# Three loads on a second queue, low halves of the weights on VectorE, and another order in the first layer of a macaron block

## The chip, the cores and the metric

The kernel runs as one program on the 8 cores of one Trainium2 chip. Each core works alone on its share of the batch; there is no exchange between them. The metric is the device time of one execution in microseconds (us), taken on the slowest of the 8 cores. The engines are named TensorE (PE, with PEld for its weight loads), VectorE (DVE), ScalarE (ACT), GpSimd (POOL) and SyncE (SP).

## What is computed

The reference is a macaron block on 32 sequences of 256 tokens with 128 features: half a feed-forward, an attention with a second-order feature map, half a feed-forward, each behind a layer normalisation without affine terms.

```
def _mole(x, W, b, A, Bm, Rw):
    gates = softmax(x @ Rw)                      # 3 experts per token
    base = x @ W + b
    z = einsum('bsd,edr->ebsr', x, A)            # rank 8 per expert
    return base + (z * gates) @ Bm / 8
def ffn(x): return _mole(relu(_mole(x, W1, b1, A1, B1, R1)), W2, b2, A2, B2, R2)   # 128 -> 512 -> 128
x = x + 0.5 * ffn(layernorm(x))
x = x + attention(layernorm(x), Wq, Wk, Wv, Wo)  # 16 heads, causal, (1 + q.k/4 + (q.k)^2/32) weights, normalised
x = x + 0.5 * ffn(layernorm(x))
```

## The kernel before

Each core has 4 sequences (s = 0 to 3), each of two tiles of 128 tokens. All weights are loaded once and stay in SBUF. Float32 products are made from float16 pairs: a tensor w becomes a high half (w rounded to float16) and a low half (the rest), and a product is hi*hi + hi*lo + lo*hi. The high halves of the weights are made on ScalarE (`w1h`, `w2h`, `awh`; `w2` is the second layer with its adapters and gates, `aw` all attention weights). The low halves are `w1l`, `w2l`, `awl`, and `b1s`, `b2s` are stacks that hold both halves of the adapters.

There is no scheduler: every engine has its program written out by hand in one order, and semaphores hold it to the others. So an engine that waits at an instruction holds everything that is written behind it.

The first feed-forward (`ff1`) goes like this. Per sequence: `stats`, `mean_var`, `add_eps` (VectorE, L142, L149, L155), `rstd` (GpSimd, L275, a power of -1/2), `norm` (VectorE, L161), `xT` (TensorE, L298, transposes), `xT_hi` (ScalarE, L234) and `xT_lo` (VectorE, L169) for the two halves of the transposed input. `hidden` and `z1` are the products with W1 and with the adapters and gates. `gates(r)` (VectorE, L188 to L207) is a chain of eight small operations, with one exponential on ScalarE between them (L241); it ends in `zs_sb` at L207, which `zsT` on TensorE (L323) waits for. `adapters1` closes the hidden layer, `h_hi` (ScalarE, L255) and `h_lo` (VectorE, L213) split it, `second` is the product with W2, `adapters2` closes that, and `residual` adds it to x. Gates come in rounds: round 0 is sequences 0 and 1 of layer one, round 1 is sequence 0 of layer two with sequence 2 of layer one, round 2 sequence 1 with sequence 3, round 3 the rest. After that VectorE makes the statistics of attention for sequence 0 (L440, L447, and L450, `att_ve`).

In the kernel before, SP issues all loads in one queue (L837 to L847): x0, x1, first, stack1, second, x2, x3, stack2, attention. `first` holds the adapters and gates of layer one and W1. GpSimd makes `w2l` in two steps (L877, a scaled copy `w2_sc`, and L880, a subtraction) between the rstd of sequence 1 and that of sequence 2; then it fills constants for attention (L885 to L898, the largest is `vf` at L893) and makes `awl` in two steps (L902, L905).

## Time and profile before

| | |
|---|---|
| time, median of 3 runs | 104.36 us (104.04 to 111.71) |
| profiled execution, slowest core (core 0) | span 102.5 us |
| spans of the 8 cores | 100.5 to 102.5 us |
| busy share on core 0: PE, DVE, ACT, POOL | 87%, 75%, 59%, 44% |
| loads | 1.76 MB read, all within about the first 11 us |

The profile is of one execution. The span is from the first to the last instruction of a core; the time of that execution is not listed apart, and the median of the runs lies 1.86 us above the span. A busy share is an average over three stages with different limits, so it doesn't tell what the first stage waits for; the timeline of each engine does.

### The profile page before, as it was taken

To read this page: it belongs to the slowest core of one execution; us is meant where nothing else is said; L and a number is where in the kernel's file an instruction comes from. 1 tells how busy PE (TensorE), PEld (TensorE's weight loads), DVE (VectorE), ACT (ScalarE), POOL (GpSimd) and SP (SyncE) were. 2 spreads that over 40 slices of the span, in tenths; PEclk is the share of its full clock that TensorE was granted. 3 is DMA by queue.
4 is the path that set the end of the run, shared out by engine and by line. 5 is a ranking of instruction groups with operands and counts; after the bars stand their busy time and mean duration, and the time that the engine had idled before them with its cause. 6 is when DMAs were issued, how large, how long until landed. Compare 5 with 4: busy or idle time off the path is not lost.

```text
span 102.5 us, 2820 instructions; the slowest of 8 cores (100.5 to 102.5 us)
## 1 busy us (share of the span) xinstructions
PE 88.8 (87%) x1107; PEld 64.6 (63%) x1107; DVE 76.6 (75%) x254; ACT 60.7 (59%) x124; POOL 45.2 (44%) x75
## 2 busy tenths in 40 slices
PE   5949936999997857999999998998999999999850
PEld 1316725997985744567467775774656789799720
DVE  4766989678898998986655648589466599987861
ACT  6025425705816949786978688669994355276040
POOL 5524589996022137383472338447954110102000
PEclk9999999599999999999999999999999999999985
DMA  2996000000000000000000000000000000001004
GB/s 57 140 252 235 2 0 0 6 3 3 0 0 6 0 3 0 0 6 0 0 6 0 0 6 0 0 10 0 0 6 0 0 0 6 0 0 51 6 7 147
DMA packets 1821, 2.46 MB, mean 24 GB/s; under 512 B 208, under 2 KB 1328, under 8 KB 1808
## 3 DMA queue, kind: packets, MB, share of 16 engines
q1 hardware_dynamic: 1808, 2.28, 8.7%
q8 instruction: 9, 0.15, 0.6%
q14 instruction: 4, 0.03, 0.1%
HBM read 1.76 MB, written 0.52 MB: 22 GB/s over the span
## 4 chain that ended last, share of the span: by engine, by line
PE 41%; DVE 31%; ACT 8%; issue 6%; DMA 6%; POOL 3%; SPq 2%; DVEq 0%; ACTq 0%
PE psH L593 10%; PE psB L593 8%; DMA x_sb<-x 6%; PE psH L642 6%; DVE ff_hl L213 5%; PE psY L291 4%; PE psH L291 4%; ACT G L523 4%; DVE att_xn L456 3%; PE psT L593 3%; DVE ff_xn_sb L161 2%; PE psY L593 2%; DVE ff_zg L203 2%; POOL ff_rs L275 2%; DVE ff_zs_sb L204 2%
## 5 line engine op out<-in xcount | busy, mean ns | idle before, releaser
L582 POOL TENSOR_SCALAR_AFFINE_SELECT G<-G 128x512 f32<-128x512 f32 x32 | 20.4, 641 | 16.3 <-ACT G L523 15.6
L523 ACT ACTIVATE G<-psH 128x768 f32<-128x768 f32 x16 | 13.1, 818 | 3.2 <-PE psH L593 3.1
L593 PE MATMUL psB<-G,vf 128*32 128x256 f32 (+1 forms) x256 | 13.7, 332 | 0.4 <-POOL G L582 0.4
L523 ACT ACTIVATE G<-psY 128x768 f32<-128x768 f32 x16 | 13.2, 825 | 0.2 <-PE psY L593 0.2
L213 DVE SCALAR_TENSOR_TENSOR ff_hl<-psH,ff_hh 128x512 f16<-128x512 f32 x15 | 10.0, 682 | 1.1 <-ACT ff_hh L255 1.0
L593 PEld LDWEIGHTS psB<-G,vf 128*32 128x32 f32 x256 | 6.7, 109 | 5.7 <-issue 2.1
L275 POOL TENSOR_TENSOR ff_rs<-ff_ve,neg_half 128x2 f32<-128x2 f32 x8 | 6.1, 769 | 9.3 <-DVE ff_ve L155 9.3
L291 PE MATMUL psY<-w2l,ff_hh 128*128 128x155 f16 x56 | 10.0, 247 | 0.0
L291 PE MATMUL psY<-w2h,ff_hh 128*128 128x155 f16 x56 | 10.0, 247 | 0.0
L255 ACT ACTIVATE ff_hh<-psH 128x512 f16<-128x512 f32 x15 | 8.2, 598 | 2.9 <-PE psH L291 2.9
L642 PE MATMUL psH<-ident,qk 128*128 128x128 f16 x128 | 8.9, 219 | 0.3 <-DVE qk L468 0.3
L241 ACT ACTIVATE ff_ex<-ff_lg 128x12 f32<-128x12 f32 (+1 forms) x9 | 1.9, 213 | 11.0 <-DVE ff_lg L190 10.9
L642 PEld LDWEIGHTS psH<-ident,qk 128*128 128x128 f16 x128 | 7.6, 98 | 1.0 <-issue 0.4
L291 PE MATMUL psH<-ff_xh,w1h 128*128 128x256 f16 x30 | 7.8, 284 | 0.0
L291 PE MATMUL psH<-ff_xh,w1l 128*128 128x256 f16 x30 | 7.7, 282 | 0.0
L161 DVE TENSOR_SCALAR ff_xn_sb<-x_sb,ff_mv,ff_rs 128x128 f32<-128x128 f32 x16 | 6.1, 477 | 1.8 <-POOL ff_rs L275 1.7
L250 ACT ACTIVATE ff_zsT<-psB 96x256 f16<-96x256 f16 (+1 forms) x11 | 4.5, 434 | 4.3 <-PE psB L323 4.3
L291 PE MATMUL psY<-w2h,ff_hl 128*128 128x155 f16 x56 | 6.7, 247 | 0.0
L468 DVE TENSOR_TENSOR qk<-psH,qk 128x512 f16<-128x512 f32 x8 | 5.4, 682 | 1.4 <-ACT qk L547 1.4
L576 POOL TENSOR_TENSOR att_rs<-att_ve,neg_half 128x2 f32<-128x2 f32 x4 | 2.8, 701 | 8.0 <-DVE att_ve L450 7.9
L1193 PE MATMUL psH<-warm 128*128 128x512 f16 x11 | 5.1, 632 | 1.2 <-DVE warm L929 1.2
L291 PEld LDWEIGHTS psY<-w2h,ff_hh 128*128 128x128 f16 x56 | 5.9, 105 | 0.2 <-DVE ff_hl L213 0.2
(175 smaller groups left out, 238.1 us busy)
## 6 DMA issues: line engine op xcount, KB each, us to landing
x_sb<-x SPq DMA_DIRECT2D x4, 128.0 KB, 4.6
out_x<-x_sb SPq DMA_DIRECT2D x4, 128.0 KB, 1.7
aw_in<-attention SPq DMA_DIRECT2D x1, 384.0 KB, 6.3
second_in<-second SPq DMA_DIRECT2D x1, 310.0 KB, 6.4
first_in<-first SPq DMA_DIRECT2D x1, 269.5 KB, 4.5
stack_in<-stack SPq DMA_DIRECT2D x1, 192.0 KB, 5.5
stack_in<-stack SPq DMA_DIRECT2D x1, 48.0 KB, 5.9
```

What stands on the lines that cost most here:

```text
L161: last = e.tensor_scalar(self.xn_sb[:, s, t, :], self.x_tile(s, t), self.mv[:, s, t, 0:1], self.rs[:, s, t:t + 1], ALU.subtract, ALU.mult)
L213: e.scalar_tensor_tensor(out=self.hl[:, s, cs, :], in0=self.hidden_banks[s][k].rearrange("p (c n) -> p c n", n=LEN), scalar=0.0, in1=self. ...
L250: e.activation(place[:, seqs[0]:seqs[-1] + 1, :], ps, ACT.Copy).then_inc(self.zsT_sb, 1)
L255: e.activation(self.hh[:, s, 2 * k:2 * k + 2, :], self.hidden_banks[s][k].rearrange("p (c n) -> p c n", n=LEN), ACT.Relu).then_inc(self.h_ ...
L275: e.tensor_tensor(rs, ve, m.neg_half[:, 0:s1 - s0, :], ALU.pow).then_inc(self.rstd, s1 - s0)
L291: return e.matmul(out, lhsT, rhs, start=start, stop=stop, skip_group_check=True)
L468: e.tensor_tensor(m.qk[:, :, which, :, 1 + which, :], m.psQK[:, which, :, :, :], m.qk[:, :, which, :, 0, :], ALU.subtract).then_inc(self.q ...
L523: e.activation(m.G[:, k, :, 0:SW], m.psS[k % 2][:, :, 0:SW], ACT.Square, bias=1.0, scale=0.25 / (WS * WS)).then_inc(self.squares, 1)
L582: e.affine_select(out=g, in_=g, compare_op=ALU.is_ge, fill=0.0, base=0, pattern=[[0, SP], [1, P]], channel_multiplier=-1).then_inc(self.ma ...
L593: return e.matmul(out, lhsT, rhs, start=start, stop=stop, skip_group_check=True, **kw)
L642: last = e.transpose(m.psSt[:, u, t * P:(t + 1) * P], rows, m.ident16[:, :])
L1193: pe.matmul(m.psH[bank][:, 0, :], warm[:, 0:P], warm[:, :], start=True, stop=True, skip_group_check=True)
```

## The change

1. **Loads.** SP issues x0, x1, x2, second, x3, attention. ScalarE issues first, stack1 and stack2 at its start, ahead of its table load.
2. **Low halves.** `w2l` and `awl` are each made by one instruction on VectorE (`scalar_tensor_tensor`, source times 4 minus the high half) in place of two on GpSimd. `w1h` and `w1l` are made in two halves of 256 columns.
3. **GpSimd.** Its four rstd follow each other; its fills wait for `norm(3)` (`ff1.xn[3]`), and the fill of `vf` leaves out the columns that other code writes or nobody reads (1760 instead of 3072 per partition).
4. **Order in the first feed-forward** on VectorE, ScalarE and TensorE, as the diff and the rows below tell.

```
@@ sync
             load_x(0)
             load_x(1)
-            sp.dma_start(first_in[:, :], first).then_inc(first_there, 16)
-            sp.dma_start(stack1_in[:, :], stack1).then_inc(stack1_there, 16)
+            load_x(2)
             sp.dma_start(second_in[:, :, :], second).then_inc(second_there, 16)
-            load_x(2)
             load_x(3)
-            sp.dma_start(stack2_in[:, :], stack2).then_inc(stack2_there, 16)
@@ gpsimd
-            pool.wait_ge(second_there, 16)
-            pool.tensor_scalar(w2_sc[:, :, :], second_in[:, :, :], WS, None, ALU.mult).then_inc(w2_scaled, 1)
-            pool.wait_ge(w2_scaled, 1)
-            pool.wait_ge(w2_hi, 1)
-            pool.tensor_tensor(m.w2l[:, :, :], w2_sc[:, :, :], m.w2h[:, :, :], ALU.subtract).then_inc(w2_made, 1)
             f1.rstd(2, 3)
             f1.rstd(3, 4)
+            pool.wait_ge(ff1.xn[3], 1)
             pool.memset(m.ones_tri[:, :], 1.0).then_inc(att_prep, 1)
...
-            pool.memset(m.vf[:, :, :, :, :, :], 0.0).then_inc(att_prep, 1)
+            pool.memset(m.vf[:, :, :, :, :, :].rearrange("p a t u r c -> p (a t u) (r c)")[:, :, HD + 1:2 * SB], 0.0).then_inc(att_prep, 1)
...
-            pool.tensor_scalar(aw_sc[:, :], aw_in[:, :], WS, None, ALU.mult).then_inc(att_prep, 1)
-            pool.tensor_tensor(m.awl[:, :], aw_sc[:, :], m.awh[:, :], ALU.subtract).then_inc(att_prep, 1)
@@ vector
+            f1.norm(0)
             dve.wait_ge(first_there, 16)
             dve.tensor_scalar(m.arh[:, :], first_in[:, 0:ZW], WS * WS, None, ALU.mult).then_inc(ar_hi, 1)
-            f1.norm(0)
+            f1.norm(1)
             low_part(m.arl[:, :], m.arh[:, :], first_in[:, 0:ZW], WS * WS, ar_hi, ar_made)
-            f1.norm(1)
-            low_part(m.w1l[:, :], m.w1h[:, :], first_in[:, ZW:], WS, w1_hi, w1_made)
+            w1_low(0)
             f1.xT_lo(0)
+            w1_low(1)
+            f1.xT_lo(1)
             f1.stats(2)
-            f1.xT_lo(1)
+            f1.gates(0, between=[(f1.mean_var, 2), (f1.add_eps, 2, 3)])
+            stack_low(stack1_in, m.b1s, 0, b1_hi, b1_made)
             f1.stats(3)
-            f1.gates(0, between=[(f1.mean_var, 2), (f1.mean_var, 3)])
-            f1.add_eps(2, 4)
-            stack_low(stack1_in, m.b1s, 0, b1_hi, b1_made)
+            f1.mean_var(3)
+            f1.add_eps(3, 4)
+            low_part(m.w2l[:, :, :], m.w2h[:, :, :], second_in[:, :, :], WS, w2_hi, w2_made)
+            f1.h_lo(0, 0)
             stack_low(stack2_in, m.b2s, 1, b2_hi, b2_made)
+            f1.h_lo(0, 1)
             f1.norm(2)
             f1.norm(3)
-            f1.h_lo(0, 0)
-            f1.h_lo(0, 1)
+            f1.h_lo(1, 0)
             f1.xT_lo(2)
-            f1.h_lo(1, 0)
+            low_part(m.awl[:, :], m.awh[:, :], aw_in[:, :], WS, aw_hi, aw_made)
             f1.gates(1, between=[(f1.h_lo, 1, 1)])
@@ scalar
+            act.dma_start(first_in[:, :], first).then_inc(first_there, 16)
+            act.dma_start(stack1_in[:, :], stack1).then_inc(stack1_there, 16)
+            act.dma_start(stack2_in[:, :], stack2).then_inc(stack2_there, 16)
...
             f1.h_hi(0, 1)
+            f1.h_hi(1, 0)
             f1.xT_hi(2)
-            f1.h_hi(1, 0)
             f1.h_hi(1, 1)
             act.wait_ge(att_there, 16)
             act.activation(m.awh[:, :], aw_in[:, :], ACT.Copy, scale=WS).then_inc(aw_hi, 1)
@@ tensor
-            f1.xT(2)
             pe.wait_ge(w2_made, 1)
-            f1.second(0)
+            f1.second(0, (0,))
+            f1.xT(2)
+            f1.second(0, (1,))
```

VectorE between the first gates and the second, before (`b1s` and `b2s` are the low halves in the stacks, `ff_hl` is h_lo, `ff_xl` is xT_lo, `ff_mx` opens a chain of gates):

```order
L155 TENSOR_SCALAR ff_ve<-ff_mv 128x4
L941 SCALAR_TENSOR_TENSOR b1s<-stack_in,row_scale,b1s 32x512
L941 SCALAR_TENSOR_TENSOR b2s<-stack_in,row_scale,b2s 32x128
L161 TENSOR_SCALAR ff_xn_sb<-x_sb,ff_mv,ff_rs 128x128 x4
L213 SCALAR_TENSOR_TENSOR ff_hl<-psH,ff_hh 128x512 x2
L169 TENSOR_TENSOR ff_xl<-psT,ff_xh 128x512
L213 SCALAR_TENSOR_TENSOR ff_hl<-psH,ff_hh 128x512
L188 TENSOR_REDUCE ff_mx<-psY 128x4
```

The same stretch of VectorE now:

```order
L924 SCALAR_TENSOR_TENSOR b1s<-stack_in,row_scale,b1s 32x512
L142 BN_STATS ff_bn<-x_sb 128x6 x2
L149 BN_AGGR ff_mv<-ff_bn 128x2 x2
L155 TENSOR_SCALAR ff_ve<-ff_mv 128x2
L924 SCALAR_TENSOR_TENSOR w2l<-second_in,w2h 128x620
L213 SCALAR_TENSOR_TENSOR ff_hl<-psH,ff_hh 128x512
L924 SCALAR_TENSOR_TENSOR b2s<-stack_in,row_scale,b2s 32x128
L213 SCALAR_TENSOR_TENSOR ff_hl<-psH,ff_hh 128x512
L161 TENSOR_SCALAR ff_xn_sb<-x_sb,ff_mv,ff_rs 128x128 x4
L213 SCALAR_TENSOR_TENSOR ff_hl<-psH,ff_hh 128x512
L169 TENSOR_TENSOR ff_xl<-psT,ff_xh 128x512
L924 SCALAR_TENSOR_TENSOR awl<-aw_in,awh 128x768
```

Two h_lo, the statistics of sequence 3 and `w2l` now stand ahead of the norms of sequences 2 and 3, and `awl` stands ahead of the second gates.

ScalarE in the same stretch, as a difference (`ff_zsT` is zsT's copy, `ff_hh` is h_hi, `ff_xh` is xT_hi):

```order
 L250 ACTIVATE ff_zsT<-psB 96x512
-L255 ACTIVATE ff_hh<-psH 128x512 x2
+L1088 ACTIVATE b2s<-stack_in,row_scale 96x128
+L255 ACTIVATE ff_hh<-psH 128x512 x3
 L234 ACTIVATE ff_xh<-psT 128x512
-L255 ACTIVATE ff_hh<-psH 128x512 x2
-L1099 ACTIVATE awh<-aw_in 128x768
+L255 ACTIVATE ff_hh<-psH 128x512
+L1095 ACTIVATE awh<-aw_in 128x768
```

One h_hi moved ahead of xT_hi of sequences 2 and 3; one h_hi and then `awh` still stand behind it.

## Rows read from the trace of the kernel before

**Rows 1.** Cores: span and mean granted TensorE clock of two cores.

```profile
core 0: 102.5 us, clock 0.968
core 1: 100.5 us, clock 0.994
```

**Rows 2.** Timeline of VectorE on core 1: start us, duration us, instruction, [idle before].

```profile
4.71 0.17 DVE L155 TENSOR_SCALAR ff_ve<-ff_mv 128x2 f32<-128x2 f32 x1
...
6.16 0.60 DVE L161 TENSOR_SCALAR ff_xn_sb<-x_sb,ff_mv,ff_rs 128x128 f32<-128x128 f32 x2
...
9.57 0.17 DVE L188 TENSOR_REDUCE ff_mx<-psY 128x4 f32<-128x12 f32 x1
...
11.23 1.30 DVE L207 TENSOR_TENSOR ff_zs_sb<-ff_zg,ff_zs_sb 128x96 f16<-128x96 f32 x1
...
13.75 1.29 DVE L161 TENSOR_SCALAR ff_xn_sb<-x_sb,ff_mv,ff_rs 128x128 f32<-128x128 f32 x4
...
17.42 0.17 DVE L188 TENSOR_REDUCE ff_mx<-psY 128x4 f32<-128x12 f32 x1
...
17.90 0.69 DVE L213 SCALAR_TENSOR_TENSOR ff_hl<-psH,ff_hh 128x512 f16<-128x512 f32 x1
...
19.57 0.87 DVE L207 TENSOR_TENSOR ff_zs_sb<-ff_zg,ff_zs_sb 128x96 f16<-128x96 f32 x1
...
22.09 1.58 DVE L207 TENSOR_TENSOR ff_zs_sb<-ff_zg,ff_zs_sb 128x96 f16<-128x96 f32 x1
...
26.23 0.17 DVE L450 TENSOR_SCALAR att_ve<-att_mv 128x2 f32<-128x2 f32 x1
```

**Rows 3.** Timeline of GpSimd on core 1.

```profile
4.96 0.73 POOL L275 TENSOR_TENSOR ff_rs<-ff_ve,neg_half 128x2 f32<-128x2 f32 x1 [0.17 <-DVE ff_ve L155]
...
10.95 1.47 POOL L880 TENSOR_TENSOR w2l<-w_sc,w2h 128x620 f16<-128x620 f32 x1 [1.44 <-ACT w2h L1089]
...
19.51 2.14 POOL L902 TENSOR_SCALAR aw_sc<-aw_in 128x768 f32<-128x768 f32 x1
21.73 1.82 POOL L905 TENSOR_TENSOR awl<-aw_sc,awh 128x768 f16<-128x768 f32 x1
```

**Rows 4.** Timeline of ScalarE on core 1.

```profile
14.26 1.09 ACT L255 ACTIVATE ff_hh<-psH 128x512 f16<-128x512 f32 x2 [0.56 <-PE psH L291]
15.56 0.60 ACT L234 ACTIVATE ff_xh<-psT 128x512 f16<-128x512 f32 x1 [0.21 <-PE psT L298]
...
17.01 0.86 ACT L1099 ACTIVATE awh<-aw_in 128x768 f16<-128x768 f32 x1
```

**Rows 5.** Timeline of TensorE on core 1, the transposes of round 2.

```profile
23.71 0.42 PE L323 MATMUL psB<-ident,ff_zs_sb 128*96 128x128 f16 x4 [1.59 <-DVE ff_zs_sb L207]
```

**Rows 6.** Timeline of VectorE on core 0.

```profile
5.02 0.17 DVE L155 TENSOR_SCALAR ff_ve<-ff_mv 128x2 f32<-128x2 f32 x1
6.18 0.18 DVE L954 TENSOR_SCALAR arh<-first_in 128x27 f16<-128x27 f32 x1 [0.99 <-DMA first_in<-first]
...
6.88 0.60 DVE L161 TENSOR_SCALAR ff_xn_sb<-x_sb,ff_mv,ff_rs 128x128 f32<-128x128 f32 x2
...
10.66 0.17 DVE L188 TENSOR_REDUCE ff_mx<-psY 128x4 f32<-128x12 f32 x1
...
28.05 0.17 DVE L450 TENSOR_SCALAR att_ve<-att_mv 128x2 f32<-128x2 f32 x1
```

**Rows 7.** Timeline of VectorE on core 7.

```profile
7.06 0.60 DVE L161 TENSOR_SCALAR ff_xn_sb<-x_sb,ff_mv,ff_rs 128x128 f32<-128x128 f32 x2
...
9.67 0.17 DVE L188 TENSOR_REDUCE ff_mx<-psY 128x4 f32<-128x12 f32 x1
```

**Rows 8.** Windows of core 0: stretch, its length, busy us (count), PEclk, DMA share, GB/s.

```profile
5.12:7.68 2.56, 1.24 (x5) 0.44 (x4) 1.57 (x8) 0.63 (x1) 0.70 (x1) 1.00 1.02 252
...
12.70:17.30 4.60, 1.86 (x16) 1.40 (x17) 4.14 (x9) 1.68 (x3) 4.25 (x7) 1.00 0.00 0
17.30:20.60 3.30, 3.30 (x32) 3.29 (x30) 2.19 (x4) 2.30 (x4) 3.24 (x6) 0.52 0.02 5
```

More of the change, by code:

```diff
@@ L743, in program @@
         second_in = sb("second_in", [P, HC, YW], F32)
-        w2_sc = sb("w2_sc", [P, HC, YW], F32)
         stack1_in = sb("stack1_in", [SK, HID], F32)
@@ L755, in program @@
         m.neg_half = sb("neg_half", [P, 2, ST], F32)
-        aw_sc = sb("aw_sc", [P, AW], F32)
         m.awh, m.awl = sb("awh", [P, AW], F16), sb("awl", [P, AW], F16)
@@ L802, in program @@
         aw_hi = sem("aw_hi")
-        w2_scaled = sem("w2_scaled")
+        aw_made = sem("aw_made")
         warm_made = sem("warm_made")
@@ L898, in _ @@
             pool.memset(m.vl[:, :, :, :, HD:HD + 1], 0.0).then_inc(att_prep, 1)
-            pool.wait_ge(att_there, 16)
-            pool.tensor_scalar(aw_sc[:, :], aw_in[:, :], WS, None, ALU.mult).then_inc(att_prep, 1)
-            pool.wait_ge(att_prep, 10)
-            pool.wait_ge(aw_hi, 1)
-            pool.tensor_tensor(m.awl[:, :], aw_sc[:, :], m.awh[:, :], ALU.subtract).then_inc(att_prep, 1)
             a.rstd(0)
@@ L923, in _ @@
             f2.residual(0)
-        ATT_PREP = 11
+        ATT_PREP = 9
         @block.vector
@@ L937, in _, with low_part, w1_low @@
                     dve.memset(ff.zs_sb[:, :, :, :, k, ER:ER + 1].rearrange("p r t i c -> p (r t i) c"), 1.0).then_inc(pads, 1)
-            def low_part(lo, hi, src, scale, hi_made, made):
-                dve.wait_ge(hi_made, 1)
+            def low_part(lo, hi, src, scale, hi_made, made, step=1):
+                dve.wait_ge(hi_made, step)
                 dve.scalar_tensor_tensor(out=lo, in0=src, scalar=scale, in1=hi, op0=ALU.mult, op1=ALU.subtract).then_inc(made, 1)
+            def w1_low(half):
+                cols = slice(half * HID // 2, (half + 1) * HID // 2)
+                low_part(m.w1l[:, cols], m.w1h[:, cols], first_in[:, ZW:][:, cols], WS, w1_hi, w1_made, half + 1)
             def stack_low(src, stack, layer, hi_made, made):
@@ L1080, in _ @@
             act.wait_ge(first_there, 16)
-            act.activation(m.w1h[:, :], first_in[:, ZW:], ACT.Copy, scale=WS).then_inc(w1_hi, 1)
+            act.activation(m.w1h[:, 0:HID // 2], first_in[:, ZW:ZW + HID // 2], ACT.Copy, scale=WS).then_inc(w1_hi, 1)
             f1.xT_hi(0)
+            act.activation(m.w1h[:, HID // 2:], first_in[:, ZW + HID // 2:], ACT.Copy, scale=WS).then_inc(w1_hi, 1)
             f1.xT_hi(1)
@@ L1089, in _ @@
             act.activation(m.w2h[:, :, :], second_in[:, :, :], ACT.Copy, scale=WS).then_inc(w2_hi, 1)
+            f1.zsT(0)
             act.wait_ge(stack2_there, 16)
             act.activation(m.b2s[:, :], stack2_in[:, :], ACT.Identity, scale=row_scale[:, 1:2]).then_inc(b2_hi, 1)
-            f1.zsT(0)
             f1.h_hi(0, 0)
             f1.h_hi(0, 1)
+            f1.h_hi(1, 0)
             f1.xT_hi(2)
-            f1.h_hi(1, 0)
             f1.h_hi(1, 1)
@@ L1209, in _ @@
             f1.z1(1)
+            pe.wait_ge(w1_made, 2)
             f1.hidden(0, 1)
@@ L1218, in _ @@
                     f1.adapters1(s, k)
+            pe.wait_ge(w2_made, 1)
+            f1.second(0, (0,))
             f1.xT(2)
-            pe.wait_ge(w2_made, 1)
-            f1.second(0)
+            f1.second(0, (1,))
             f1.z1(2)
@@ L1242, in _ @@
             pe.wait_ge(att_prep, ATT_PREP)
+            pe.wait_ge(aw_made, 1)
             a.project(0, 0, 0, False)
```

## The prediction

> **What bounds the kernel now.** I read the cores first [rows 1]: core 0 sets the time with a span of 102.5 us, and core 1 runs the same program in 100.5. Then I read the timeline of VectorE on both cores for two marks: the first operation of the first gates (L188, I call it G) and the variance of attention's first sequence (L450, I call it A). On core 1 G is at 9.57 and A at 26.23 [rows 2], on core 0 at 10.66 and 28.05 [rows 6]. From A to the end of the span it is 74.3 us on core 1 (100.5 - 26.23) and 74.5 on core 0 (102.5 - 28.05). So the two cores differ before A and hardly after it: all that a core loses in the first feed-forward it keeps to the end. The change touches only what stands before A, so its worth is the shift of A on the slowest core. A is G plus a stretch of 16.66 us on core 1 and 17.39 on core 0. The median of the runs is 1.86 us above the profiled span, and I carry that along unchanged.
>
> Before G there are two waits. VectorE can't normalise before `first` is there, since `arh` stands in front of the norms: on core 0 it sat idle for 0.99 us until 6.18 [rows 6], long after the variance of sequence 1 at 5.02. And from the end of the norm of sequence 1 to G it takes 2.81 us on core 1 (6.76 to 9.57), 3.18 on core 0 (7.48 to 10.66) and only 2.01 on core 7 (7.66 to 9.67) [rows 2, 6, 7].
>
> Between G and A, VectorE is stopped by GpSimd. The last operation of a gate chain, L207, took 1.30, 0.87 and 1.58 us in the three rounds of core 1 [rows 2], each time beside a long GpSimd operation on SBUF: `w2l`, `aw_sc`, `awl` [rows 3]. In the first round, L207 ended at 12.53, just as `w2l` did at 12.42. Unhindered I take 0.26 for it, an estimate from its 96 columns beside the 0.60 of two norms of 128. TensorE paid for the third of these stops with 1.59 us of waiting [rows 5].
>
> **The change part by part.** All on core 1, in us after G.
>
> *The three stops go.* With `w2l` and `awl` off GpSimd and the fills behind norm(3), nothing long runs on it beside the three chains. That is 1.04 + 0.61 + 1.32 = 2.97 us of VectorE. What remains on GpSimd is the power of sequence 2 (0.73 [rows 3]), which now starts inside the first chain. It can stop one small operation for 0 to 0.7; I take 0, since the chain's early operations read PSUM.
>
> *What comes onto VectorE.* A `scalar_tensor_tensor` of 512 columns took 0.69 [rows 2], of which about 0.09 overlaps the next; by columns `w2l` (620) costs 0.71 and `awl` (768) 0.87. The statistics of sequence 3, which filled a wait before G, now stand behind the first gates, with mean and variance by themselves: about 0.9. Together 2.5 us, so VectorE alone would gain 0.5. But two waits are new, and I follow the chain.
>
> - The chain of gates ends at 1.92 (1.66 + 0.26) instead of 2.96. From its end over zsT, its copy and adapters1 to the first h_hi it took 1.73 (12.53 to 14.26 [rows 2, 4]); now h_hi starts at 3.66 and h_lo can start at 4.28. VectorE has until then b1s, stats(3), its variance and `w2l`, which end at about 4.1. They are hidden, with 0.2 to spare.
> - h_lo, b2s, h_lo and the norms of sequences 2 and 3 follow: 0.60 + 0.25 + 0.60 + 1.04, so the norms end at 6.8. Before they ended at 5.47 (13.75 + 1.29 - 9.57 [rows 2]). This is the core of the matter: the norms lose 1.3 us against G, although they run faster.
> - ScalarE could start xT_hi 0.52 after the norms (15.04 to 15.56 [rows 2, 4]), now at 7.36. Behind it stand h_hi(1,1) and `awh`. Before `awh` started 1.45 behind xT_hi with two h_hi between (15.56 to 17.01 [rows 4]); with one of them, 0.48 less, it starts at 8.33 and ends at 9.19. VectorE has finished xT_lo at 8.6 and waits 0.6 for it: **`awl` is a new wait**, and behind it stand the second gates, h_lo(1,1) and all of round 2. The second gates start at 9.22 + 0.87 = 10.1, before at 7.85 (17.42 - 9.57).
> - From the second gates h_lo(1,1) ended 1.17 later (18.59 [rows 2]). TensorE then needed until 22.12 (23.71 - 1.59 [rows 5]) for second(1), z1(3), two hidden, zsT, a third hidden, and the adapters, that is 3.53, and was ready for zsT(2). Now: 10.1 + 1.17 + 3.53 = 14.8. VectorE is ready for it at 10.1 + 6.25 - 0.61 - 1.32 = 14.4, the 6.25 being the way from the second gates to the end of the third chain (17.42 to 23.67). So **TensorE, no longer VectorE, is the later one**, and the gain of the last two stops goes into the wait for `awh`.
> - From zsT(2) to A it was 2.52 (23.71 to 26.23). A is now at G + 17.3.
>
> So the stretch is 17.3, against 16.66 on core 1 and 17.39 on core 0: 0.65 lost on the one, 0.1 gained on the other. If the wait for `awh` didn't exist it would be 16.7; with the power's full stop 18.0.
>
> *The start.* On core 0 the variance of sequence 1 starts at 5.02 [rows 6]; on core 1 the power starts 0.25 behind and takes 0.73 [rows 2, 3], and 0.08 later the norm can start, 6.1, ending at 6.7 instead of 7.48. Against that, `first` (269 KB) now travels beside x0 and x1. At the 252 GB/s of the full stretch [rows 8] it takes 1.07 us of the engines' time, so x1 is later by 0 to 1.07; I take 0.4, a little under the middle, as x0 lands ahead of most of it. The norm ends at 7.1. stats(2) no longer stands in front of xT_lo(1), where core 0 waited for x2, so I take core 1's 2.81 to G: 9.9 instead of 10.66, a gain of 0.75. On core 1, by the same steps, 5.77 + 0.60 + 0.4 + 2.81 = 9.6: no gain, its `first` came early. `second` now lands behind x2 (128 KB, half a microsecond more); `w2h` waits for the exponential anyhow. The three issues on ScalarE delay its table load and `ident16`, which TensorE needs only at the first transposes; hidden. The two halves of `w1h` and `w1l` cost 0.1 more and let hidden start with the first half; even.
>
> The Trainium skill ("DMA: Bandwidth & Descriptors", Issuing engines are not separate DMA queues) says that DMAs issued by several engines interleave on the same 16 DMA engines, and that this saves only issue time. By it the second queue brings no bandwidth, which is the high end of the 0 to 1.07; the DMA share of 1.02 at 252 GB/s with one queue [rows 8] agrees that there is none to be had.
>
> *Sum.* Core 0: 9.9 + 17.3 = 27.2 against 28.05, so -0.85 and a span of 101.65. Core 1: 9.6 + 17.3 = 26.9, a span of 101.2, slower than before but not the slowest. 104.36 - 0.85 = **103.5 us**. The cores come closer together, and the slowest gains less than 1%.
>
> **The rivals.**
>
> 1. *The stretch is shorter, and the start fast.* For it: core 7 took 2.01 from norm to G, 0.8 less than core 1, and TensorE's pause before those products now shrinks. If also `awh` is there in time (0.6), the time is 103.5 - 0.8 - 0.6 = 102.1, with x1 undelayed 101.7. Against it: the order on ScalarE is fixed, and two of the three cores shown took 2.81 and more.
>
> 2. *The clock falls, slower than before.* On core 0 TensorE was busy for 1.86 of 4.60 us before 17.30, and then the granted clock was 0.52 for 3.3 us with TensorE busy throughout [rows 8]. In the new order TensorE has pauses from G + 2 to G + 11: before adapters1, before each part of second(0), and before the last products of second(1). If a core drops to half clock there, its 3.3 us hold 1.65 us of work, and the other 1.65 lie in front of zsT(2), where TensorE is the later one: 103.5 + 1.65 = 105.2. It decides once the pauses around xT(2) on any of eight cores are as long as core 0's were. Against it: second(0, (0,)) was put into one of the pauses.
>
> 3. *The second queue takes from x what it gives to first.* x1 is later by the full 1.07, and the time is 103.5 + 0.67 = 104.2: no change.
>
> **How the numbers follow.** My forecast 0.45, rival 1 0.20, rival 2 0.13, rival 3 0.22. A measurement of this kernel tells about 2%, 2.09 us, from no change: faster means under 102.3, slower over 106.4. Faster takes most of rival 1: 0.17. Slower takes rival 2 together with a late x1 or the power's stop (105.2 + 0.67 + 0.7): 0.08. The rest 0.75. The range: 101.8, almost down to rival 1 with all its terms, to 105.5, over rival 2.
>
> **What would show it.** In the profile after: L207 at about 0.26 to 0.35 in all three rounds; from the first L188 to L450 about 17.3; a wait of VectorE of about 0.6 at `awl` for `awh`; the norms of sequences 2 and 3 ending 6.8 after G; TensorE without a wait for L207 in round 2; cores within 1 us of each other. A stretch of 16.5 or less would mean that the wait at `awl` isn't there; one over 18 a halved clock or a stop by the powers. G on the slowest core under 9.2 would prove the start worth more than I take, over 10.4 that x1 pays for `first`. The prediction fails if A doesn't carry over to the end any more.

## The result, and the profile after

| | |
|---|---|
| time after, median of 4 runs | 106.03 us (105.87 to 106.44) |
| time before, beside it on the same chip, median of 4 | 104.57 us |
| ratio after / before | 1.0144, 95% interval 1.0101 to 1.0188 |
| profiled execution after, slowest core (core 0) | 106.18 us, span 104.4 us |
| spans of the 8 cores | 102.3 to 104.4 us |

The change made the kernel 1.4% slower, 2.5 us above the forecast of 103.5 and 0.5 above the upper end of the range. One of the four runs before (111.71 us) had one die in a slower state, and the ratios in this text leave such runs out, so a ratio need not be the quotient of the two medians beside it. Core 0 again sets the time:

```profile
core 0: 104.4 us, clock 0.992
core 1: 104.2 us, clock 0.963
...
core 4: 103.0 us, clock 0.972
```

The timeline of VectorE on core 0, which answers to [rows 6] and [rows 2]:

```profile
4.12 0.49 DVE L142 BATCH_NORM_STATS2 ff_bn<-x_sb 128x6 f32<-128x128 f32 x2 [1.16 <-DMA x_sb<-x]
...
4.92 0.17 DVE L155 TENSOR_SCALAR ff_ve<-ff_mv 128x2 f32<-128x2 f32 x1
7.03 0.48 DVE L142 BATCH_NORM_STATS2 ff_bn<-x_sb 128x6 f32<-128x128 f32 x2 [1.94 <-DMA x_sb<-x]
...
7.83 0.17 DVE L155 TENSOR_SCALAR ff_ve<-ff_mv 128x2 f32<-128x2 f32 x1
...
8.42 0.17 DVE L943 TENSOR_SCALAR arh<-first_in 128x27 f16<-128x27 f32 x1
8.84 0.60 DVE L161 TENSOR_SCALAR ff_xn_sb<-x_sb,ff_mv,ff_rs 128x128 f32<-128x128 f32 x2 [0.24 <-POOL ff_rs L275]
...
12.25 0.17 DVE L188 TENSOR_REDUCE ff_mx<-psY 128x4 f32<-128x12 f32 x1 [0.79 <-PE psY L291]
...
13.92 0.26 DVE L207 TENSOR_TENSOR ff_zs_sb<-ff_zg,ff_zs_sb 128x96 f16<-128x96 f32 x1
...
17.11 0.69 DVE L213 SCALAR_TENSOR_TENSOR ff_hl<-psH,ff_hh 128x512 f16<-128x512 f32 x1 [0.45 <-ACT ff_hh L255]
...
18.81 1.10 DVE L161 TENSOR_SCALAR ff_xn_sb<-x_sb,ff_mv,ff_rs 128x128 f32<-128x128 f32 x4
...
21.08 0.69 DVE L169 TENSOR_TENSOR ff_xl<-psT,ff_xh 128x512 f16<-128x512 f32 x1 [0.56 <-ACT ff_xh L234]
22.30 0.96 DVE L924 SCALAR_TENSOR_TENSOR awl<-aw_in,awh 128x768 f16<-128x768 f32 x1 [0.53 <-ACT awh L1095]
...
25.12 0.26 DVE L207 TENSOR_TENSOR ff_zs_sb<-ff_zg,ff_zs_sb 128x96 f16<-128x96 f32 x1
...
27.01 0.26 DVE L207 TENSOR_TENSOR ff_zs_sb<-ff_zg,ff_zs_sb 128x96 f16<-128x96 f32 x1
...
29.84 0.17 DVE L450 TENSOR_SCALAR att_ve<-att_mv 128x2 f32<-128x2 f32 x1
```

Read it in three pieces.

*Before G.* The variance of sequence 1 stood at 5.02 before [rows 6] and stands at 7.83 now. VectorE sits idle 1.16 us for x0 and then 1.94 us for x1. `arh` doesn't wait any more. G is at 12.25, not at 10.66.

*From G to A.* 29.84 - 12.25 = 17.59 us, before 17.39. All three L207 take 0.26 us. Before it was 1.30, 0.87 and 1.58 on core 1 [rows 2], but on core 0 itself only the first was stopped:

```profile
12.32 1.30 DVE L207 TENSOR_TENSOR ff_zs_sb<-ff_zg,ff_zs_sb 128x96 f16<-128x96 f32 x1
...
23.05 0.26 DVE L207 TENSOR_TENSOR ff_zs_sb<-ff_zg,ff_zs_sb 128x96 f16<-128x96 f32 x1
...
25.23 0.26 DVE L207 TENSOR_TENSOR ff_zs_sb<-ff_zg,ff_zs_sb 128x96 f16<-128x96 f32 x1
```

There `aw_sc` (20.90 to 23.04) and `awl` (23.12 to 24.81) ran on GpSimd without meeting an L207; only an L203 beside `awl` took 0.54 instead of 0.26. So most of what the prediction takes off for the second and third stop was not there to be gained on the core that sets the time. That core lost its time before in another way: its four norms took 1.95 us where core 1 needed 1.29, and its granted clock was 0.52 for 3.3 us [rows 8].

In the changed kernel the norms of sequences 2 and 3 end at 19.91, that is G + 7.66. Then come 0.56 of waiting for xT_hi and 0.53 for `awh`.

*From A on.* 104.4 - 29.84 = 74.6 us, before 74.5. On the eight cores this tail is 74.2 to 74.6 us, in this run and in every experiment below (once 74.7). So the loss of 1.9 us in the span of core 0 is 1.6 before G, 0.2 between G and A and 0.1 behind A.

The timeline of ScalarE on core 0 shows the issues and the fate of `first`:

```profile
0.80 0.40 ACTq L1070 DMA_DIRECT2D first_in<-first  x1
1.23 0.46 ACTq L1071 DMA_DIRECT2D stack_in<-stack  x1
...
4.29 0.42 ACT L1076 ACTIVATE w1h<-first_in 128x256 f16<-128x256 f32 x1 [0.48 <-DMA first_in<-first]
...
16.48 1.57 ACT L255 ACTIVATE ff_hh<-psH 128x512 f16<-128x512 f32 x3 [0.27 <-PE psH L291]
20.45 0.60 ACT L234 ACTIVATE ff_xh<-psT 128x512 f16<-128x512 f32 x1 [2.40 <-PE psT L298]
...
21.42 0.85 ACT L1095 ACTIVATE awh<-aw_in 128x768 f16<-128x768 f32 x1
```

`first` was there at 4.29 for `w1h`, 1.9 us before it had been there for `arh` in [rows 6] (6.18). The gain that the change was to bring came, and it is useless: on VectorE the statistics of x1 stand ahead of the first norm, and nothing that reads `first` is of use before that norm. No run moves the first norm ahead of the statistics of x1, so what that would have given is not known. The issues to landing, in the DMA view of core 0 (KB each, median us to landing):

```profile
x_sb<-x SPq DMA_DIRECT2D x4, 128.0 KB, 5.8
...
stack_in<-stack ACTq DMA_DIRECT2D x1, 192.0 KB, 5.6
...
first_in<-first ACTq DMA_DIRECT2D x1, 269.5 KB, 3.5
```

Before, the rows of x and `first` on core 0 were

```profile
x_sb<-x SPq DMA_DIRECT2D x4, 128.0 KB, 4.6
...
first_in<-first SPq DMA_DIRECT2D x1, 269.5 KB, 4.5
```

From issue to landing `first` gained a microsecond, and the x tiles lost 1.2 in their median. The trace also has the time of each of the sixteen completions of a load, and these tell which loads travel together. In the median of the eight cores the last completion of x0 was at 4.40 us and that of `first` at 4.63, that of x1 at 6.20 and that of `stack1` at 6.43. Before, x0 and x1 stood alone at the head of the one queue and were complete at 3.00 and 3.88. So x0 did not land ahead of `first` but with it, and x1 landed with `stack1`: each x tile took as long as the longer rows beside it. On core 0 thirteen of the sixteen completions of x1 were there by 5.1 us, and the last two came at 7.0. The middle one was 1.2 us later than before, the last one 2.8.

And in windows, core 0 after, the columns as in [rows 8]:

```profile
2.20:5.20 3.00, 3.00 (x9) 0.95 (x7) 1.26 (x9) 2.01 (x3) 0.85 (x6) 1.00 1.11 268
5.20:7.80 2.60, 0.51 (x2) 0.00 (x0) 0.73 (x4) 0.00 (x0) 0.68 (x1) 1.00 0.67 162
```

In the first window the DMA engines are full (share 1.11), with x0, x1, `first` and `stack1` on their way. In the second TensorE is busy for 0.51 of 2.60 us: it has run out of warming products and waits. The timeline of TensorE on core 0 says for how long, and at what pace it then works:

```profile
8.65 0.66 PE L298 MATMUL psT<-ident,ff_xn_sb 128*128 128x128 f32 x2 [2.94 <-DVE ff_xn_sb L161]
...
10.40 0.42 PE L291 MATMUL psH<-ff_xh,w1h 128*128 128x256 f16 x1
...
13.50 0.42 PE L291 MATMUL psH<-ff_xh,w1l 128*128 128x256 f16 x1
...
14.24 0.27 PE L291 MATMUL psH<-ff_xh,w1h 128*128 128x256 f16 x1
...
14.90 0.39 PE L323 MATMUL psB<-ident,ff_zs_sb 128*96 128x128 f16 x4
```

The pause is 2.94 us. (On core 0 before it was 1.32, on core 1 0.61.) The products of 256 columns behind it took 0.42 us each, one every 0.21; from 14.24 they took 0.27, one every 0.11. 256 columns in 0.21 us is the lower of TensorE's two levels, 1.2 GHz, and in 0.11 the upper, 2.4. The column PEclk doesn't show it on core 0. The records of the clock in this core's trace begin at 13.89 us, and where there is none the column reads 1.00, so here the durations have to be read.

The lower level was there in the kernel before as well: on core 0 and core 1 the first products took 0.42 us, and those of 0.27 began at 10.6 us on both, that is at G on core 0 and 1.0 behind it on core 1. New is how long it lasts behind G, to 1.7 us on core 0 and 2.9 on core 1. On core 1 the column shows it:

```profile
9.60:11.58 1.98, 1.98 (x21) 1.41 (x20) 1.09 (x5) 0.94 (x2) 0.00 (x0) 0.50 0.00 0
12.00:15.00 3.00, 3.00 (x19) 2.25 (x18) 2.80 (x14) 0.81 (x2) 0.69 (x1) 0.59 0.01 3
```

On core 1 the upper level came back only near the end of the second window, G is at 11.58 and zsT at 14.84, 3.26 us behind G. Core 4, whose products took 0.42 until 10.4 and 0.27 from 11.8 on, so that it was at the upper level from G on, needed 2.08 (11.62 to 13.70). It is the core at the upper pace in what follows. The difference is 1.2 us, and it is all of the difference between the stretches of these cores, 18.21 and 17.07.

### The profile page after: what moved, and what is told of

Same layout as the page of the kernel before. It is cut to its first block, busy times and chain, and to the rows that moved or that the text cites. A ratio compares the mean times of both kernels' runs of the same rounds, so it can differ in the third digit from the quotient of the medians.

```text
span 104.4 us, 2819 instructions; the slowest of 8 cores (102.3 to 104.4 us)
## 1 busy us (share of the span) xinstructions
PE 88.3 (85%) x1107; PEld 63.5 (61%) x1107; DVE 76.6 (73%) x258; ACT 60.8 (58%) x125; POOL 37.1 (36%) x71
## 4 chain that ended last, share of the span: by engine, by line
PE 46%; DVE 29%; ACT 9%; DMA 6%; issue 5%; POOL 1%; SPq 0%; ACTq 0%
PE psH L291 10%; PE psH L593 10%; PE psB L593 8%; DVE ff_hl L213 7%; PE psH L642 6%; DMA x_sb<-x 6%; ACT G L523 4%; DVE att_xn L456 3%; DVE ff_xn_sb L161 3%; PE psT L593 2%; PE psY L593 2%; PE psY L291 2%; ACT ff_hh L255 2%; PE psB L323 1%; ACT ff_xh L234 1%
## 5 line engine op out<-in xcount | busy, mean ns | idle before, releaser
L213 DVE SCALAR_TENSOR_TENSOR ff_hl<-psH,ff_hh 128x512 f16<-128x512 f32 x15 | 10.1, 683 | 1.2 <-ACT ff_hh L255 1.2
L291 PE MATMUL psY<-w2h,ff_hh 128*128 128x155 f16 x56 | 9.0, 231 | 0.1
L291 PE MATMUL psY<-w2l,ff_hh 128*128 128x155 f16 x56 | 9.0, 231 | 0.0
L291 PE MATMUL psH<-ff_xh,w1h 128*128 128x256 f16 x30 | 8.3, 299 | 0.0
L291 PE MATMUL psH<-ff_xh,w1l 128*128 128x256 f16 x30 | 8.3, 297 | 0.0
L241 ACT ACTIVATE ff_ex<-ff_lg 128x12 f32<-128x12 f32 (+1 forms) x9 | 1.9, 214 | 10.2 <-DVE ff_lg L190 10.2
L291 PE MATMUL psY<-w2h,ff_hl 128*128 128x155 f16 x56 | 6.2, 232 | 0.7 <-DVE ff_hl L213 0.7
L234 ACT ACTIVATE ff_xh<-psT 128x256 f16<-128x256 f32 (+1 forms) x4 | 2.0, 489 | 7.9 <-PE psT L298 7.9
L576 POOL TENSOR_TENSOR att_rs<-att_ve,neg_half 128x2 f32<-128x2 f32 x4 | 2.8, 694 | 10.6 <-DVE att_ve L450 10.5
L161 DVE TENSOR_SCALAR ff_xn_sb<-x_sb,ff_mv,ff_rs 128x128 f32<-128x128 f32 x16 | 5.3, 379 | 1.6 <-POOL ff_rs L275 1.6
L142 DVE BATCH_NORM_STATS2 ff_bn<-x_sb 128x6 f32<-128x128 f32 x16 | 3.9, 283 | 3.2 <-DMA x_sb<-x 3.1
```

The source lines that it names most:

```text
L142: last = e.bn_stats(self.bn[:, s, t, :], self.x_tile(s, t))
L161: last = e.tensor_scalar(self.xn_sb[:, s, t, :], self.x_tile(s, t), self.mv[:, s, t, 0:1], self.rs[:, s, t:t + 1], ALU.subtract, ALU.mult)
L213: e.scalar_tensor_tensor(out=self.hl[:, s, cs, :], in0=self.hidden_banks[s][k].rearrange("p (c n) -> p c n", n=LEN), scalar=0.0, in1=self. ...
L291: return e.matmul(out, lhsT, rhs, start=start, stop=stop, skip_group_check=True)
```

## The experiments

Mark G, mark A and the tail are used as in the prediction. The variance of sequence 1 (second L155 of VectorE) is the mark for x1's arrival: its median over the eight cores was 4.8 us before (4.5 to 5.1) and 7.0 after (6.2 to 7.8). The kernels ran on three chips, each beside the kernel before: the loads of before, the new loads alone, `awh` ahead and norms first on one (before 104.16 us there, median of 19), the two ways to split the second queue, more warming products and both undone on another (104.66, 19), and the last four of this section on a third (104.34, 7). Between chips the ratios are compared, not the times.

**Loads of before in the changed kernel.** On SP the order of before, nothing on ScalarE:

```diff
             load_x(0)
             load_x(1)
-            load_x(2)
+            sp.dma_start(first_in[:, :], first).then_inc(first_there, 16)
+            sp.dma_start(stack1_in[:, :], stack1).then_inc(stack1_there, 16)
             sp.dma_start(second_in[:, :, :], second).then_inc(second_there, 16)
+            load_x(2)
             load_x(3)
+            sp.dma_start(stack2_in[:, :], stack2).then_inc(stack2_there, 16)
```

> The changed kernel with the loads of before: all on SP's queue, in the order x0, x1, first, stack1, second, x2, x3, stack2, attention. Everything else is as changed. Theory P (the second queue takes from x what it gives to first: on the changed core 0, x1 landed 2.8 us later than before, and that is what the first gates are late by): the norm of sequence 1 ends near 6.9 us, the first gates (G, first L188) start near 9.7 to 10.2 on the slowest core instead of 12.25, the way from G to attention's first variance (A, L450) stays at 17 to 18, and the time is 103.9 us, between 103.3 and 104.6. Rival O (the new order costs the time): G hardly moves and the time stays at 105.5 or more.

Measured: 103.61 us, ratio 0.9962 [0.9927, 0.9997]. The variance of sequence 1 is back at 5.1 (median), G between 8.9 and 10.3, the stretch 17.04 to 17.64. The loads cost 1.8 points of the ratio (1.0144 to 0.9962), more than the whole loss; the rest of the change makes the kernel faster by 0.4%, with an interval that just leaves out no change. On TensorE the products before G took 0.42 us on two cores only, and from G to zsT it was 2.05 to 2.08 on all eight (2.08 to 3.26 in the changed kernel). The stretch is 17.04 to 17.07 on four cores; on the other four, with 17.21 to 17.64, the granted clock fell to 0.50 somewhere between G + 3 and G + 9.

**New loads alone, in the kernel before.** The same edit the other way round.

> The kernel before with only the loads of the change: ScalarE issues first, stack1 and stack2, SP issues x0, x1, x2, second, x3, attention. Theory P: x1 lands near 5.4 to 7 us as in the changed kernel, G is as late as there (10 to 12), the way from G to A stays at 16.7, so the slowest core has A near 28.9 and the time is 105.1 us (104.7 to 105.6), slower than before by 0.5. Rival O: the loads are harmless, 104.6 or less.

Measured: 105.68 us, ratio 1.0227 [1.0160, 1.0295]. The variance of sequence 1 is at 7.3, G at 10.9 to 12.8, the stretch as before (16.65, core 0 17.37). The loss is in the loads, whatever stands behind them; it is 2.3%, with an interval that takes in the 1.8 points that it costs in the changed kernel.

**Only first on the second queue.** `stack1` behind x2 and `stack2` behind x3, on SP:

```diff
             load_x(2)
+            sp.dma_start(stack1_in[:, :], stack1).then_inc(stack1_there, 16)
             sp.dma_start(second_in[:, :, :], second).then_inc(second_there, 16)
             load_x(3)
+            sp.dma_start(stack2_in[:, :], stack2).then_inc(stack2_there, 16)
@@ scalar
             act.dma_start(first_in[:, :], first).then_inc(first_there, 16)
-            act.dma_start(stack1_in[:, :], stack1).then_inc(stack1_there, 16)
-            act.dma_start(stack2_in[:, :], stack2).then_inc(stack2_there, 16)
```

> The changed kernel with only first on ScalarE's queue; stack1 goes on SP's queue behind x2, stack2 behind x3. In the changed kernel the rows of x1 travel beside those of stack1 and stack2. If it is the bytes on the other queue that hold x1 up, x1 then has the engines to itself after first, near 4 us, and lands at about 5.0 on the median core instead of 6.2; G is 1.2 us earlier and the time is 104.9 us (104.5 to 105.3). Rival: first alone does the harm, x1 at 6 and 105.8.

Measured: 104.90 us, ratio 1.0026 [0.9982, 1.0069]. The variance of sequence 1 is at 5.9, 1.1 later than before, and the other half of the 2.2 belonged to what stood behind `first` on ScalarE's queue. By the completions (medians), x0 and `first` are there at 4.20 and 4.48, again together, and x1, with nothing beside it, at 4.97 instead of 6.20. So the delay of x1 that is left is that of x0, passed on. VectorE on core 0:

```profile
4.52 0.49 DVE L142 BATCH_NORM_STATS2 ff_bn<-x_sb 128x6 f32<-128x128 f32 x2 [1.57 <-DMA x_sb<-x]
...
5.40 0.48 DVE L142 BATCH_NORM_STATS2 ff_bn<-x_sb 128x6 f32<-128x128 f32 x2
```

x1 no longer makes it wait; x0 does, 1.57 us. (With the loads of before, core 0 began these at 2.90 and 4.08.)

**First in two pieces.** The same bytes on the same queue, but rows of 1132 and 1024 bytes instead of 2156, and who reads `first` waits for both:

```diff
-            act.dma_start(first_in[:, :], first).then_inc(first_there, 16)
+            act.dma_start(first_in[:, 0:283], first[:, 0:283]).then_inc(first_there, 16)
+            act.dma_start(first_in[:, 283:], first[:, 283:]).then_inc(first_there, 16)
```

> The changed kernel with first loaded in two halves of columns on ScalarE's queue (rows of 1132 and 1024 bytes per partition instead of 2156). In the changed kernel a row of x has 1024 bytes. If the 16 engines take turns between the two queues row by row (theory R, shares by rows), x gets about half instead of a third of the bytes while both queues are full, so x0 and x1 land some 0.3 to 0.5 us earlier (x1 on the median core at 5.8 instead of 6.2) and the time is 105.7 us or less. Rival B (shares by bytes, or a delay of the second queue as such): x1 as in the changed kernel, 106.0.

Measured: 104.59 us, ratio 0.9896 [0.9806, 0.9986]. (The quotient of the two medians is 0.999. By either number the kernel is faster than the changed one with its 1.0144.) The variance of sequence 1 is at 6.3, 0.8 earlier than with whole rows. The completions tell why (medians): x0 is there at 4.06 with the first piece at 4.15, x1 at 5.43 with the second piece at 5.69, and `stack1` at 7.61 with x2 at 7.53. So x1 now travels beside the second piece, and `stack1`, which travelled beside x1 in the changed kernel, beside x2. In each of the kernels with two queues the loads of the two went in step, one for one, whatever their bytes; so of two queues that take turns, the one with rows of 2 KB carries more than the one with rows of 1 KB. The edit has a second effect: ScalarE's third and fourth issue come 0.5 us later (`stack1` at 1.72 instead of 1.23). That is still 2.3 us before x0 is complete, so it is not likely to be the cause, but no run here sets the two apart.

**More warming products.** `WARM_UPS` from 10 to 15 in the changed kernel, so that TensorE has less of a pause while x1 is late.

> The changed kernel with 15 instead of 10 warm-up products on TensorE, which last until about 7.8 us at the lower clock and so cover its pause before the first transposes (2.94 us on core 0). If part of the loss is TensorE's clock (after the late x1 its first products ran at the lower level on most cores, 2.81 us from norm to G against 1.82 on core 6, and the hidden products behind G held up zsT by 0.6), G comes up to 0.8 us earlier against the norm of sequence 1 and the way from G to A falls to 17.07 on all cores: 105.0 us. Rival: the clock is not part of it, or the warm-ups themselves are in the way, 106.0.

Measured: 104.50 us, ratio 0.9967 [0.9922, 1.0011]. The variance of sequence 1 is as late as in the changed kernel (6.9), yet 1.8 points of the ratio are back, as many as the loads of before give. TensorE on core 0:

```profile
7.64 0.41 PE L298 MATMUL psT<-ident,ff_xn_sb 128*128 128x128 f32 x2
...
8.97 0.27 PE L291 MATMUL psH<-ff_xh,w1h 128*128 128x256 f16 x1
```

The warming products end at 7.50, so there is hardly a pause ahead of the transposes, the products of 256 columns take 0.27, and from the end of the second norm to G it is 1.79 us (8.42 to 10.21) instead of 2.81. The stretch is 17.04 to 17.07 on six cores and 17.66 on two, where the granted clock fell to 0.50 at G + 9. So the late x1 costs twice: by itself, and by the pace of TensorE behind the pause that it makes. The first part is not bought back: A on the slowest core of the profiled executions is at 28.48, against 29.84 in the changed kernel and 27.38 with the loads of before. By these, the warming products give back about half of what the loads cost.

**awh ahead of xT_hi(2).**

```diff
-            f1.xT_hi(2)
-            f1.h_hi(1, 1)
             act.wait_ge(att_there, 16)
             act.activation(m.awh[:, :], aw_in[:, :], ACT.Copy, scale=WS).then_inc(aw_hi, 1)
+            f1.xT_hi(2)
+            f1.h_hi(1, 1)
```

> The changed kernel with the high half of attention's weights (awh) made on ScalarE ahead of xT_hi of sequences 2 and 3 instead of behind h_hi(1,1). ScalarE sat idle for 2.4 us there. If VectorE's wait for awh (0.53 us before awl) is a bound, as the prediction had it, the way from G to A gets 0.5 shorter and the time is 105.5 us. Rival: TensorE or the chain of norms bounds it anyway, 106.0.

Measured: 105.32 us, ratio 1.0138 [1.0102, 1.0174]. VectorE on core 0 shows `awl` without the wait of 0.53:

```profile
20.67 0.69 DVE L169 TENSOR_TENSOR ff_xl<-psT,ff_xh 128x512 f16<-128x512 f32 x1 [0.56 <-ACT ff_xh L234]
21.28 0.95 DVE L924 SCALAR_TENSOR_TENSOR awl<-aw_in,awh 128x768 f16<-128x768 f32 x1
```

The shortest stretch of a core is 16.44 instead of 17.07, and the span of the slowest core 103.3 instead of 104.4; but the ratio hardly moved, 1.0138 beside 1.0144. (The quotients of the medians are 1.011 and 1.014.) The wait was real and worth 0.6 us after G in the trace. That the time got shorter by as much is not shown, and why the ratio doesn't follow is open.

**Norms first.** The norms of sequences 2 and 3 ahead of both h_lo, the transposes and xT_hi ahead to match:

```diff
             low_part(m.w2l[:, :, :], m.w2h[:, :, :], second_in[:, :, :], WS, w2_hi, w2_made)
+            f1.norm(2)
+            f1.norm(3)
             f1.h_lo(0, 0)
...
             f1.h_lo(0, 1)
-            f1.norm(2)
-            f1.norm(3)
-            f1.h_lo(1, 0)
             f1.xT_lo(2)
+            f1.h_lo(1, 0)
@@ scalar
-            f1.h_hi(1, 0)
             f1.xT_hi(2)
+            f1.h_hi(1, 0)
@@ tensor
-            pe.wait_ge(w2_made, 1)
-            f1.second(0, (0,))
             f1.xT(2)
-            f1.second(0, (1,))
+            pe.wait_ge(w2_made, 1)
+            f1.second(0)
```

> The changed kernel with the order of before in one place: on VectorE the norms of sequences 2 and 3 directly behind w2l and ahead of the h_lo of sequence 0, xT_lo ahead of h_lo(1,0), on ScalarE xT_hi ahead of h_hi(1,0), on TensorE xT(2) ahead of second(0) in one piece. If the later norms are what the new order costs (they ended 7.7 us behind G instead of 5.5), awl starts about 1.3 us earlier and the time is 104.8 us (104.5 to 105.3). Rival: the h_lo and second(0) that now come later take their place as the bound, 106.0 or more.

Measured: 104.23 us, ratio 1.0014 [0.9973, 1.0056]. The stretch is 16.01 or 16.02 on all eight cores. VectorE on core 0, with G at 11.10:

```profile
15.43 1.28 DVE L161 TENSOR_SCALAR ff_xn_sb<-x_sb,ff_mv,ff_rs 128x128 f32<-128x128 f32 x4
...
19.57 0.96 DVE L924 SCALAR_TENSOR_TENSOR awl<-aw_in,awh 128x768 f16<-128x768 f32 x1
20.45 0.16 DVE L188 TENSOR_REDUCE ff_mx<-psY 128x4 f32<-128x12 f32 x1
...
27.12 0.17 DVE L450 TENSOR_SCALAR att_ve<-att_mv 128x2 f32<-128x2 f32 x1
```

The norms end at G + 5.6, there is no wait at xT_lo nor at `awl`, and the second gates start at G + 9.35, before at 7.85, in the changed kernel on the core at the upper pace at 10.4. This part of item 4 of the change cost 1.1 us of stretch at least, and 2.2 where TensorE was slow; it was the second loss, and it hid the gain of the three short L207 (16.02 now, 16.66 before on core 1). The run changes the order on three engines at once, so what each of them gives by itself is not shown.

**Both undone.** Norms first, and the loads of before.

> The changed kernel with both undone: the loads of before, and the norms of sequences 2 and 3 ahead of the h_lo as in the last set. What is left of the change: low halves on VectorE, the fills behind the norms, norm(0) ahead of the wait for first. If the two costs add up, G is near 9 to 10.3 and the way from G to A 16.0 on all cores, so A is at 26.3 or earlier on the slowest core and the time is 1.1 to 1.5 us under that of the run with the old loads alone: 102.4 us (102.0 to 102.9), ratio to before about 0.983. Rival: the gains overlap, 103.3 or more.

Measured: 102.25 us, ratio 0.9750 [0.9689, 0.9812], with G at 8.7 to 10.2 and the stretch at 15.99 to 16.25. If the two costs add, the loads take 0.018 off the 1.0144 and the norms 0.013, which makes 0.983. That is just above this interval; the same program again, on the third chip, has it inside:

> The same program as in the run with the old loads and the norms first, beside the three that vary it. Theory (the two costs of the change add, and without both of them the rest of the change is a gain): about 102.3 us again, ratio about 0.98. Rival (the 0.975 was a good draw of four runs): 103 or more, ratio over 0.985.

Measured: 102.36 us, ratio 0.9797 [0.9741, 0.9853].

**The same with 13 warming products**, and **with the norm of sequence 1 ahead of `arh`** besides.

> Old loads, norms first, and 13 warming products in place of 10, so that TensorE's pause ahead of the transposes of sequence 1 is short. Theory (the lower clock behind that pause costs 0.5 to 1 us before the first gates on the cores that show it): G at 8.3 to 9.3 on all cores, about 101.6 us. Rival (the longer warming delays the transposes of sequence 0, and with x1 early only some cores had the lower clock, not the slowest): G as before, 102.3 us.

> As the one before (old loads, norms first, 13 warming products), and VectorE does the norm of sequence 1 ahead of arh, so that it no longer waits for first there. Theory (that wait, 0.70 us on core 0, stands ahead of the transposes of sequence 1, whose product stands ahead of the gates): G earlier by 0.3 to 0.7, about 101.2 us. Rival (G is bound by w1h and w1l, which need first anyway): the same as without it.

Measured: 101.95 us, ratio 0.9759 [0.9705, 0.9813], and 101.92 us, ratio 0.9746 [0.9678, 0.9814]. The first gains 0.4 us on its neighbour, about half of what was expected and with intervals that overlap; G is at 8.5 to 9.5, where it was at 8.5 to 10.2. The second gains nothing more: G is at 8.9 to 9.65, though its norm no longer waits. On core 5, the latest, the norm of sequence 0 ended at 5.34, and its transposes started at 6.78, behind the last of the 13 warming products: these now hold up what they were to help. The result is the rival's; that `first` binds G there is not shown. These two have the shortest times of the study, 2.4 and 2.5% under the kernel before; the ratio of the first run of both undone, 0.9750 on another chip, is no higher.

**Fills early.** As the kernel with both undone, but GpSimd's fills don't wait for norm(3):

```diff
-            pool.wait_ge(ff1.xn[3], 1)
```

> Old loads, norms first, and GpSimd's fills for attention don't wait for norm(3), so they run beside the first gates. Theory (a long GpSimd operation beside VectorE's SBUF operations stretches them, as L207 in the kernel before): the first L207 or the norms take longer (L207 0.8 to 1.6 us instead of 0.26), and the rstd of sequence 3 comes later behind the fills; A minus G 16.6 to 18 instead of 16.0, about 103.5 us. Rival (fills only write, and a write alone doesn't hold VectorE up): L207 0.26, and A minus G 16.0 to 16.3, 102.3 us.

Measured: 103.22 us, ratio 0.9877 [0.9819, 0.9935], 0.9 us slower than without. VectorE and GpSimd on core 0:

```profile
13.53 1.96 DVE L161 TENSOR_SCALAR ff_xn_sb<-x_sb,ff_mv,ff_rs 128x128 f32<-128x128 f32 x4
```

```profile
12.99 1.18 POOL L275 TENSOR_TENSOR ff_rs<-ff_ve,neg_half 128x2 f32<-128x2 f32 x1 [2.27 <-DVE ff_ve L155]
14.11 0.31 POOL L876 MEMSET ones_tri<- 128x256 f16 x1
14.36 0.99 POOL L878 MEMSET qk<- 128x512 f16 x2
```

The four norms take 1.96 us instead of 1.27: one of them starts at 14.20 and ends at 15.43, just behind the two fills of `qk`. On all eight cores it is 1.96, and the stretch is 16.7 instead of 16.0 on four. It is 17.0 on two and 17.6 and 18.1 on the last two, and on these four cores the granted clock fell to 0.50 behind G, on core 0 from 14.6 to 21.5 us, which the fills needn't have caused. L207 stays at 0.26, as no fill stands beside it. So the waiting of the fills in the changed kernel was a part that paid.

The Trainium skill ("SBUF — State Buffer", SBUF: two separate sides) says that VectorE and GpSimd share one pair of ports as an exclusive lock, not as a split of bandwidth, that a VectorE operation with two SBUF inputs needs it only against a GpSimd operation that reads SBUF, and that the one that starts first holds it for its whole instruction. The first and third L207 of core 1 before agree: they ended 0.11 us behind `w2l` and behind `awl`. The second ended 1.2 us before `aw_sc` did (20.44 and 21.65), which a lock for the whole instruction doesn't explain. That all three fell to 0.26 when the long operations left GpSimd agrees again. Whether the norm that ended behind the fills, which only write, waited for the same lock, no run here shows.

## Why the prediction was wrong, step by step

**The step that failed: "so x1 is later by 0 to 1.07; I take 0.4, a little under the middle, as x0 lands ahead of most of it".** x1 was later by 2.8 us on core 0 (the variance at 7.83 instead of 5.02) and by 2.2 in the median. Three things were wrong in it. The bound counted `first` alone, but `stack1` (192 KB) stands behind it on the same queue and is issued 0.43 us later, long before x1 has landed; with `first` alone the delay is 1.1. The reason for going under the middle was wrong: x0 did not land ahead of `first` but with it (4.40 and 4.63 us), itself 1.4 late, and x1 with `stack1` (6.20 and 6.43). And it took the bytes of `first` at full rate for the most that x could lose. Both loads together, 461 KB at the 252 GB/s, are only 1.83 us, less than the 2.2 of the median and the 2.8 of core 0. On core 0 the excess is in the last two of the sixteen completions of x1, at 7.0, where the fourteenth was at 5.5; why these two are late is open. With x1 at 2.8 in the place of 0.4, the sum gives G = 9.9 + 2.4 = 12.3 on core 0, and measured was 12.25. So all of the miss on the slowest core before G is this one term, and it is 2.4 of the 2.6 us by which A was missed there (29.84 against 27.2).

**Rival 3 named the mechanism** ("the second queue takes from x what it gives to first") and had the same price ceiling, so it said 104.2 where 106.0 came. The sentence from the Trainium skill ("DMA: Bandwidth & Descriptors", Issuing engines are not separate DMA queues) that the two queues interleave on the same engines agrees with the trace, where x0 landed with `first` and x1 with `stack1`; what it was worth is only in the runs. The last landing of all, that of attention's weights, moved only from 10.4 to 10.1 us in the median.

**"I take core 1's 2.81 to G"**: right in size on core 0, exactly (9.44 to 12.25), and in part by luck. The 2.81 of core 1 was a time with TensorE at the lower level (its products took 0.42 us), which the prediction did not say; the changed kernel had it again on four cores, since TensorE's pause ahead of these products grew on core 0 from 1.32 to 2.94 us. Rival 1 had it shrink. At the upper level it would have been 1.79, as the run with more warming products shows.

**The three stops go**: right, L207 took 0.26 in every round of every core. But they were read on core 1; on core 0 before, only the first was there. The 17.3 for the new stretch doesn't hang on that, as it is built up from core 1's way. It takes for granted that core 0's own losses, norms of 1.95 us and a clock of 0.52, don't come again, and they didn't.

**h_hi at G + 3.66 and the norms' end at G + 6.8**: on core 4, at the upper pace, h_hi is at 3.66 to the hundredth (15.28 - 11.62) and the norms end at 7.14, since `w2l` took 0.80 where I had 0.71, the norms 1.11 for 1.04, and the two h_lo with b2s between them 1.70 for 1.45. On core 0 h_hi is at 4.23, and the norms end at 7.66.

**awl is a new wait**: right in place and size, 0.53 on every core where I had 0.6.

**TensorE, no longer VectorE, is the later one**: right, but by less than 0.1 us where the sum had 0.4; L207 ended at 27.27. The transposes of round 2 had no idle time in front of them, where they had 1.59 [rows 5]:

```profile
27.37 0.39 PE L323 MATMUL psB<-ident,ff_zs_sb 128*96 128x128 f16 x4
```

**A at G + 17.3**: 17.07 on the core at the upper pace, 17.59 on core 0, 18.21 on core 1, and 17.5 or more on seven of the eight.

**Rival 2, the clock**: it came, in another place. It was put around xT(2), with 1.65 us; it stands at the products before and behind G, and costs 0.4 to 1.1 in the stretch and 1.0 before G. The part in the stretch goes with the late x1: with the loads of before, the way from G to zsT was at the upper pace on all cores. The part before G was there on core 1 in the kernel before too. Where x1 was early or the warming longer, the granted clock fell in the place that the rival named, on four cores and on two, and cost up to 0.6 us there, not 1.65.

**The carrying of A to the end**: right.

## What to carry to other kernels

A second queue of loads gave next to nothing here, where the DMA engines were full; it took from the loads that were issued first, and more so with longer rows. Before moving a load, ask which load the first work waits for, and sum up all that is issued ahead of its landing, on every queue. A late first input is paid twice where it leaves TensorE without work, and a few more warming products buy the second payment back. When an engine takes on work, put it behind what other engines wait for: here norms ahead of the split of the hidden layer were worth 1.1 us. And before counting a wait as a gain, look whether it is there on the core that sets the time.
